# Edge gate of a graph network: which engine makes the one-hots, the sums over types and the last step

## The chip, the cores and the metric

The kernel runs on one core of one Trainium2 chip. The metric is the device time of one execution in microseconds; it is measured several times and the median counts. The profile shows one execution, with the engines TensorE (PE, and PEld for its weight loads), VectorE (DVE), ScalarE (ACT), GpSimd (POOL) and SyncE (SP).

## The reference

Four graph layers are applied in turn to x (100,000 nodes x 48 features), over 25,000 edges sorted by dst. After each, x becomes layernorm(x + layer(x)). Layers 0 to 2 gather rows over the edges, sum them per node, and layers 1 and 2 multiply by a 48x48 matrix. The change touches only what layer 3 needs of each edge, the gate:

```
gate = silu(edge_attr @ W1.T + b1) @ W2.T + b2          # edge_attr: 40 values an edge, gate: 48
adapt_logit = sum(emb[z[src]] * (emb[z[dst]] @ adaptW.T))  # z: a node's type, one of 119
gate = gate + adapt_logit
msg = gate * h[dst] * (cw * node_vec[dst])              # cw: a cosine cutoff of the edge's distance
```

None of the gate depends on what the layers before make of x, so the kernel computes it early.

## The kernel before, in words

Edges lie as 128 partitions x 196 columns. They are worked on in NBLK = 7 blocks of R = 28 columns, each block in 7 groups of 4 columns (512 edges), 49 groups in all. The kernel is a row of stages; each engine has its own program, in an order written out by hand, and engines meet by semaphores only. Six of the seven blocks are turns of a loop on each engine, the seventh is written out behind the loop.

The stage of the change runs beside the gathering of layer 1: GpSimd gathers rows of y_table into one of two halves of `ring`, 14 indirect DMAs a half (L431). ScalarE takes each half over in `take_terms` (L557, L545 and L548: copies into `sub` and into `mask`), VectorE runs a scan over it in `summed` (L1223), and ScalarE copies the sums back in `give_back` (L567). In each block ScalarE does this twice, at fixed places of its program: `take_terms` ahead of group 0, `give_back` and `take_terms` behind group 2, `give_back` behind group 6.

The gate of group g takes these steps:

- VectorE (L1379, in `one_hots`) compares the types of the four columns with 0..119 and writes one-hot matrices of src and of dst (`ohs`, `ohd`, bf16, 128x480 each), one group ahead.
- TensorE transposes the src one-hots into PSUM in bf16 (L950, four matmuls against `identb`), and ScalarE copies them to `zT` (L689, 120x512).
- TensorE multiplies zT by the 120x120 table of all pairs of types, in three bf16 parts (L962, twelve matmuls), which leaves the row of src's type for each edge.
- TensorE multiplies the edge attributes by W1 (L967), ScalarE makes silu of it into h1T (L696), and TensorE multiplies that by W2 (L972).
- VectorE multiplies L962's result by `ohd` (L1392), sums over the types into `lg` (L1394), adds it to L972's result (L1396) and multiplies by `t1`, the edge's factor, into `GX` (L1399).

TensorE's order in a group is L962, L967, L950 of the next group, a wait for silu, L972. TensorE may begin L962 of a group when the results of two groups before are used up (`mlp_used`). ScalarE's order is silu (L696), copy of the next zT (L689), and, at the places named, the transfers of the ring.

When the last group is through, VectorE goes on with `carries` (L1259 and behind), which waits for the last `give_back`; from it follow the rows that GpSimd scatters in the next stage.

Of the kernel before, what the change touches and what calls it, by code (L numbers as in the profile page):

```python
# [6 lines left out]
P = 128  # L7
D = 48
# [28 lines left out]
BF16 = mybir.dt.bfloat16  # L37
# [32 lines left out]
@contextmanager  # L70
def loop(eng, times, per):

    with eng.Fori(0, times) as i:
        before = {c: c.n for c in per}
        for c, k in per.items():
            c.turn = i * (k * c.step)
        yield i
        for c, k in per.items():
            assert c.n - before[c] == k * c.step, (c.sem, c.n - before[c], k * c.step)
            c.turn = 0  # L80
    for c, k in per.items():
        c.n = before[c] + times * k * c.step

def bass_gnn(nc, A, OUT):
    ALU, ACT, X = mybir.AluOpType, mybir.ActivationFunctionType, mybir.AxisListType.X
    ctx = ExitStack()
    with ctx:
        def sb(name, shape, dt=F32):
            return ctx.enter_context(nc.sbuf_tensor(name, shape, dt))
# [25 lines left out]
        def blk(table, k, w=D):  # L115
# [5 lines left out]
        GX = sb("GX", [P, CE, RW - D])  # L121
# [5 lines left out]
        sq = sb("sq", [P, 2, R, D])  # L127
# [26 lines left out]
        t1 = sb("t1", [P, CE])  # L154
# [3 lines left out]
        identb = sb("identb", [P, P], BF16)  # L158
# [48 lines left out]
        h1T = doflat[0:D + 1, 512:1024]  # L207
        va, vb = (doflat[:, 1100 + k * SORT_C:1100 + (k + 1) * SORT_C] for k in range(2))
        zT = doflat[0:Z, 0:256].bitcast(BF16)
        prod = sq[:, :, :, :].rearrange("p h c d -> p (h c d)")[:, 1700:1700 + 4 * Z].rearrange("p (c z) -> p c z", z=Z)  # L210
        gsum = doflat[:, 2400:2400 + 4 * D].rearrange("p (c d) -> p c d", d=D)
        lg = sb("lg", [P, 4])
        iotaz = sb("iotaz", [P, Z], BF16)
        restT = sb("restT", [D + 1, P])
        ew = t1[:, :]
# [20 lines left out]
            "mlp_ld0", "mlp_ld1", "mlp_ld2", "mlp_ld3", "mlp_free", "hots", "mlp_t", "mlp_a", "mlp_o", "mlp_g",  # L236
            "mlp_used",
            "rec_ready", "rec_st", "srt_ready", "srt_st", "srt_ld",
            "rb_st0", "rb_st1", "rb_ld0", "rb_ld1", "ring_read", "h2_ready", "h2_st", "by_src")}
        FROM_DMA = ("look", "g_ld", "g_fill", "g_st", "consts", "edges", "ea48", "xa_ld0", "xa_ld1", "ld0", "ld1",  # L240
                    "st0", "st1", "fill0", "fill1", "sc0", "sc1", "mlp_ld0", "mlp_ld1", "mlp_ld2", "mlp_ld3", "rec_st",
                    "srt_st", "srt_ld", "rb_st0", "rb_st1", "rb_ld0", "rb_ld1", "h2_st")
# [1 line left out]
        def views(*names):  # L244
            return [Count(S[n], 16 if n in FROM_DMA else 1) for n in names]
# [285 lines left out]
        def _(act):  # L531
            own, = views("act")
# [151 lines left out]
            mt, = views("mlp_t")  # L684
            mfree = S["mlp_free"]

            def one_hots():
                act.wait_ge(mt.sem, mt.up())
                nc.scalar.activation(zT, psO[0][0:Z, 0:256].bitcast(BF16), ACT.Copy).then_inc(S["mlp_a"], 1)  # L689

            def factors(i, last=False):
                take_terms(2 * i, 0)
                for g in range(R // 4):
                    act.wait_ge(mt.sem, mt.up())
                    act.sem_inc(mfree, 1)
                    nc.scalar.activation(h1T[0:D, :], psA[0:D, :], ACT.Silu, bias=bm1[:, 0:1]).then_inc(S["mlp_a"], 1)  # L696
                    if not (last and g == R // 4 - 1):
                        one_hots()
                    if g == 2:
                        give_back(2 * i, 0)  # L700
                        take_terms(2 * i + 1, 1)
                give_back(2 * i + 1, 1)

            one_hots()
            with loop(act, NBLK - 1, {mt: 2 * R // 4, fill[0]: H, fill[1]: H, spread: 6, scanned: 2, returned: 2}) as i:
                factors(i)
            factors(NBLK - 1, True)

# [128 lines left out]
        def _(pe):  # L837
# [104 lines left out]
            hots, ma, mused = views("hots", "mlp_a", "mlp_used")  # L942
            mld = views("mlp_ld0", "mlp_ld1", "mlp_ld2", "mlp_ld3")

            def one_hots(g):

                pe.wait_ge(hots.sem, hots.up())
                pe.sem_inc(S["pe_turns"], 1)
                for j in range(4):
                    last = T.transpose(psO[0][0:Z, 0:256].bitcast(BF16)[:, j * P:(j + 1) * P],  # L950
                                       ohs[:, OH[g], j, :], identb[:, :])
                last.then_inc(S["mlp_t"], 1)

            def factors(last_block=False):
                for g in range(R // 4):
                    bank = (psB, psC, psB, psC, psB, psC, psO[1])[g]
                    pe.wait_ge(ma.sem, ma.up())
                    pe.wait_ge(mused.sem, mused.up())
                    pe.sem_inc(S["pe_turns"], 1)
                    for j in range(4):  # L960
                        for part in range(3):
                            last = T.matmul(bank[:, j * Z:(j + 1) * Z], zT[:, j * P:(j + 1) * P], logit[:, part, :],  # L962
                                            start=part == 0, stop=part == 2)
                    last.then_inc(S["mlp_o"], 1)
                    pe.wait_ge(mld[g % 4].sem, mld[g % 4].up())
# [8 lines left out]
                    last.then_inc(S["mlp_g"], 1)  # L974

            one_hots(0)
            with loop(pe, NBLK - 1, {hots: R // 4, mld[0]: 2, mld[1]: 2, mld[2]: 2, mld[3]: 1, ma: 2 * R // 4,
                                     mused: R // 4}) as i:
                factors()
            factors(True)  # L980

            flip()
            flip_back(0)
# [17 lines left out]
        def _(dve):  # L1001
# [34 lines left out]
            V.memset(mask[:, :, 0:1], 0.0).then_inc(own.sem, own.add())  # L1036
            V.memset(MG[:, 0:1, :], 0.0).then_inc(own.sem, own.add())
            dve.wait_ge(S["consts"], 16 * 17)
            one(V.tensor_scalar(c2e[:, :], c2e[:, :], 2.0, None, ALU.add))
            one(V.tensor_scalar(rows[:, 0, :], rows[:, 0, :], 0.0, None, ALU.max))  # L1040
            one(V.tensor_reduce(mu[:, 0, 0:1], rows[:, 0, :], X, ALU.add))
# [332 lines left out]
            mo, mg = views("mlp_o", "mlp_g")  # L1374

            def one_hots(slot, g):

                for oh, types in ((ohs, zbs), (ohd, zbd)):
                    V.tensor_tensor(oh[:, OH[g], :, :], down(iotaz[:, :], 4), along(types[:, bass.ds(slot, 4)], Z),  # L1379
                                    ALU.is_equal).then_inc(own.sem, own.add())  # L1380
                dve.wait_ge(own.sem, own.now())
                dve.sem_inc(S["hots"], 1)

            def factors(i, last=False):
                for g in range(R // 4):
                    if not (last and g == R // 4 - 1):
                        one_hots(i * R + 4 * (g + 1), (g + 1) % (R // 4))
                    if g in (0, 4):
                        summed(g // 4)
                    c4 = bass.ds(i * R + 4 * g, 4)  # L1390
                    dve.wait_ge(mo.sem, mo.up())
                    one(V.tensor_tensor(prod, (psB, psC, psB, psC, psB, psC, psO[1])[g][:, 0:4 * Z].rearrange(  # L1392
                        "p (c z) -> p c z", z=Z), ohd[:, OH[g], :, :], ALU.mult))
                    one(V.tensor_reduce(lg[:, :], prod, X, ALU.add))  # L1394
                    dve.wait_ge(mg.sem, mg.up())
                    one(V.tensor_tensor(gsum, (psG, psT[1], psG, psT[1], psG, psT[1], psT[0])[g][:, 0:4 * D].rearrange(  # L1396
                        "p (c d) -> p c d", d=D), along(lg[:, :]), ALU.add))
                    dve.sem_inc(S["mlp_used"], 1)
                    one(V.tensor_tensor(GX[:, c4, 0:D], gsum, along(t1[:, c4]), ALU.mult))  # L1399

            one_hots(0, 0)
            with loop(dve, NBLK - 1, {own: 6 * R // 4, mo: R // 4, mg: R // 4, spread: 6}) as i:
# [265 lines left out]
```

## Time and profile before

| | |
|---|---|
| time, median of 3 runs | 3074.62 us (3070.11 to 3076.99) |
| the profiled execution | 3070.04 us, its span 3068.2 us |
| VectorE busy | 2023.5 us, 66% |
| GpSimd busy | 2043.5 us, 67% |
| TensorE matmuls busy | 745.3 us, 24% |
| ScalarE busy | 636.9 us, 21% |

Busy time is a share of the whole span, an average over stages with different limits. The stage of the change, from 1056 to 1356 us, is under a tenth of the span. In a timeline a row gives the start and length of an instruction and, in brackets, how long its engine was idle before it and what ended that.

### The profile page before, as it was taken

Reading aid. Unit: us, or ns where it says so; the run is one execution under the profiler, and the core shown is the slowest. Engines: PE = TensorE matmul, PEld = TensorE weight load, DVE = VectorE, ACT = ScalarE, POOL = GpSimd, SP = SyncE. Lnnn points to the kernel's source line nnn. Section 1 sums busy time; section 2 is a strip of 40 time slices with the busy share of each in tenths; the row PEclk is TensorE's granted clock in tenths of the full one; section 3 lists DMA queues with packets and bytes.
Section 4 is the critical chain, followed back from the end, with each engine's and each line's share of the span. In section 5 each row is a group of like instructions: output and inputs, shape, how many; then the busy total and the mean of one; then the engine's idle time right before and its main releaser. Section 6 shows DMA issues by size and latency. Waiting matters only on the chain. (4 is left out here: it accounts for less than half of the span.)

```text
span 3068.2 us, 19614 instructions
## 1 busy us (share of the span) xinstructions
PE 745.3 (24%) x3478; PEld 536.4 (17%) x3478; DVE 2023.5 (66%) x2590; ACT 636.9 (21%) x1034; POOL 2043.5 (67%) x1894
## 2 busy tenths in 40 slices
PE   5710000004777599972220000005200000000000
PEld 1100000004666455552220000005200000000000
DVE  7988987687767655654374058774598698656551
ACT  0011221112333333321110022221122223211110
POOL 4777777604777777706777277776677777637776
PEclk9955555556656555555555555555555555555555
DMA  3297576502434211100039933441222222100000
GB/s 115 42 321 241 183 244 226 187 0 82 135 125 148 68 31 30 30 13 13 15 27 78 75 107 108 136 121 50 60 75 81 60 76 76 49 11 14 15 14 14
DMA packets 154307, 267.94 MB, mean 87 GB/s; under 512 B 87656, under 2 KB 112314, under 8 KB 154146
## 3 DMA queue, kind: packets, MB, share of 16 engines
q1 hardware_dynamic: 92786, 198.90, 23.3%
q0 software_dynamic: 56448, 44.04, 8.4%
q10 hardware_dynamic: 5040, 24.69, 2.2%
q14 instruction: 27, 0.22, 0.0%
q8 instruction: 6, 0.10, 0.0%
HBM read 135.62 MB, written 137.21 MB: 89 GB/s over the span
## 5 line engine op out<-in xcount | busy, mean ns | idle before, releaser
L1286 DVE TENSOR_REDUCE var<-sq 128x28 f32<-128x1344 f32 x119 | 181.1, 1551 | 171.9 <-ACT sq L584 171.7
L847 PE MATMUL psG<-ident,tail 128*49 128x128 f32 x10 | 4.5, 446 | 1158.2 <-DVEq L1029 1158.2
L431 POOL DMA_INDIRECT ring<-edge_records,idx x196 | 233.4, 1191 | 70.0 <-issue 59.5
L431 POOL DMA_INDIRECT ring<-h_by_src,idx x196 | 226.7, 1156 | 70.3 <-issue 59.2
L471 POOL DMA_INDIRECT out<-sumb,idx x196 | 227.3, 1160 | 68.9 <-issue 57.3
L431 POOL DMA_INDIRECT ring<-x_table,idx x196 | 224.8, 1147 | 70.1 <-issue 58.3
L471 POOL DMA_INDIRECT x_table<-sumb,idx x196 | 219.4, 1120 | 74.4 <-issue 56.6
L431 POOL DMA_INDIRECT ring<-xa_table,idx x196 | 220.5, 1125 | 70.6 <-issue 58.7
L471 POOL DMA_INDIRECT y_table<-sumb,idx x196 | 216.6, 1105 | 68.4 <-issue 56.9
L584 ACT ACTIVATE sq<-du 128x1344 f32<-128x1344 f32 x126 | 164.7, 1320 | 434.4 <-DVE du L1280 409.0
L431 POOL DMA_INDIRECT ring<-y_table,idx x196 | 208.4, 1064 | 69.3 <-issue 57.6
L431 POOL DMA_INDIRECT ring<-in_xaux,idx x196 | 195.8, 999 | 70.3 <-issue 58.4
L847 PEld LDWEIGHTS psG<-ident,tail 128*49 128x49 f32 x10 | 1.6, 157 | 1160.5 <-DVEq L1029 1143.0
L423 POOL COPY idx<-put 128x14 int32 (+1 forms) x42 | 29.5, 703 | 260.5 <-ACT sumb L611 260.5
L861 PE MATMUL psT<-ident,din 128*96 128x128 f32 x392 | 94.5, 390 | 309.7 <-DMA din<-x_table 309.7
L876 PE MATMUL psO<-w1b,hT 97*128 97x96 f32 x504 | 104.2, 380 | 159.7 <-ACT hT L603 159.6
L603 ACT ACTIVATE hT<-psT 96x512 f32<-96x512 f32 (+1 forms) x168 | 88.0, 535 | 259.2 <-PE psT L861 259.2
L876 PEld LDWEIGHTS psO<-w1b,hT 97*128 97x128 f32 x504 | 98.0, 291 | 166.3 <-ACT hT L603 166.1
L861 PEld LDWEIGHTS psT<-ident,din 128*96 128x96 f32 x392 | 71.8, 197 | 312.7 <-DMA din<-x_table 311.0
L1223 DVE TENSOR_TENSOR_SCAN sumb<-mask,sub 128x720 f32<-128x720 bf16 x56 | 92.8, 1657 | 27.9 <-ACT mask L548 23.3
L1277 DVE TENSOR_REDUCE mu<-du 128x28 f32<-128x1344 f32 x70 | 106.1, 1549 | 3.0
L1280 DVE SCALAR_TENSOR_TENSOR du<-mu,du 128x1344 f32<-128x1344 f32 x70 | 106.6, 1555 | 1.4
(285 smaller groups left out, 3104.3 us busy)
## 6 DMA issues: line engine op xcount, KB each, us to landing
din<-in_xaux SPq DMA_DIRECT2D x56, 728.0 KB, 5.8
x_table<-do SPq DMA_DIRECT2D x56, 672.0 KB, 3.8
din<-x_table SPq DMA_DIRECT2D x56, 672.0 KB, 5.7
xa_table<-din SPq DMA_DIRECT2D x28, 728.0 KB, 3.8
y_table<-GX SPq DMA_DIRECT2D x28, 672.0 KB, 5.7
out<-do SPq DMA_DIRECT2D x28, 672.0 KB, 3.7
records_by_src<-ring ACTq DMA_DIRECT2D x14, 693.0 KB, 3.6
GX<-records_by_src ACTq DMA_DIRECT2D x14, 693.0 KB, 4.1
```

Source lines behind the costliest of these rows:

```text
L423: nc.gpsimd.tensor_copy(idx[:, h, :], of[:, bass.ds(c * H, H)]).then_inc(own.sem, own.add())
L431: pool.indirect_dma_start(ring[:, h, t, 0:w], None, table, bass.IndirectOffsetOnAxis(ap=idx[:, h, t:t + 1], axis=0), **skip).then_inc(fill ...
L471: pool.indirect_dma_start(table, bass.IndirectOffsetOnAxis(ap=idx[:, h, t:t + 1], axis=0), stage[:, h, t, :], None, bounds_check=last_row, ...
L584: nc.scalar.activation(sq[:, h, :, :], u, ACT.Square).then_inc(S["squared"], 1)
L603: nc.scalar.activation(hT[0:96, g % 2, 0:w], psT[g % 2][0:96, 0:w], ACT.Copy).then_inc(S["hT_ready"], 1)
L847: T.transpose(psG[0:D + 1, 0:P], tail[:, :], ident[:, :]).then_inc(S["pe_done"], 1)
L861: last = T.transpose(psT[g % 2][0:96, j * P:(j + 1) * P], rows_of[:, (4 * g + j) * 96:(4 * g + j + 1) * 96], ident[:, :])
L876: last = T.matmul(psO[k % 6][:, j * 96:(j + 1) * 96], hT[0:97, g % 2, j * P:(j + 1) * P], weights[:, :], start=True, stop=True)
L1223: return V.tensor_tensor_scan(sums_row[:, part], mask_row, terms_row[:, part], 0.0, ALU.mult, ALU.add)
L1277: V.tensor_reduce(mu[:, h, :], x, X, ALU.add).then_inc(own.sem, own.add())
L1280: V.scalar_tensor_tensor(u, along(mu[:, h, :]), -1.0 / D, x, ALU.mult, ALU.add).then_inc(S["centered"], 1)
L1286: V.tensor_reduce(var[:, h, :], sq[:, h, :, :], X, ALU.add).then_inc(S["var_ready"], 1)
```

## The change

VectorE keeps the one-hots of dst and the product with them. The rest of its part in the gate goes to ScalarE, and the one-hots of src are made in another way:

- TensorE no longer transposes one-hots: it multiplies a column of types, repeated 120 times (a stride of zero), by the identity, so that each of 120 PSUM rows holds the 128 types of a column, in fp32.
- ScalarE makes the one-hot from it in two steps: |type - p| for partition p (`place_z` is -p), to bf16 `away`, and then Relu(1 - |type - p|) into zT. The second waits for the first.
- ScalarE sums the product over types with four Copies, one a column, each with `accum_out` into one element of `lg`.
- VectorE copies four elements of t1 and multiplies the sums by them, into `lg` 4 to 7.
- ScalarE writes GX with four Identities, one a column of 48, with `scale` = t1 and `bias` = sum x t1, reading L972's result from PSUM.

All of this (`gates`) stands in ScalarE's program between the one-hots of the next group and the transfers of the ring. Three semaphores are new: `mlp_p` (product made), `mlp_l` (sums made), `mlp_x` (factors made).

```diff
             def one_hots():
                 act.wait_ge(mt.sem, mt.up())
-                nc.scalar.activation(zT, psO[0][0:Z, 0:256].bitcast(BF16), ACT.Copy).then_inc(S["mlp_a"], 1)
+                nc.scalar.activation(away, psO[0][0:Z, :], ACT.Abs, bias=place_z[0:Z, 0:1]).then_inc(own.sem, own.add())
+                act.wait_ge(own.sem, own.now())
+                nc.scalar.activation(zT, away, ACT.Relu, bias=zT_one[0:Z, 0:1], scale=-1.0).then_inc(S["mlp_a"], 1)
+
+            def gates(i, g):
+                act.wait_ge(mp.sem, mp.up())
+                for j in range(4):
+                    nc.scalar.activation(prod[:, j, :], prod[:, j, :], ACT.Copy, accum_out=lg[:, j:j + 1]
+                                         ).then_inc(own.sem, own.add())
+                act.wait_ge(own.sem, own.now())
+                act.sem_inc(S["mlp_l"], 1)
+                act.wait_ge(mx.sem, mx.up())
+                act.wait_ge(mg.sem, mg.up())
+                for j in range(4):
+                    nc.scalar.activation(GX[:, bass.ds(i * R + 4 * g + j, 1), 0:D].rearrange("p c d -> p (c d)"),
+                                         (psG, psT[1], psG, psT[1], psG, psT[1], psT[0])[g][:, j * D:(j + 1) * D],
+                                         ACT.Identity, bias=lg[:, 4 + j:5 + j], scale=lg[:, 8 + j:9 + j]
+                                         ).then_inc(own.sem, own.add())
+                act.wait_ge(own.sem, own.now())
+                act.sem_inc(S["mlp_used"], 1)
 
             def factors(i, last=False):
...
                     if not (last and g == R // 4 - 1):
                         one_hots()
+                    gates(i, g)
                     if g == 2:
                         give_back(2 * i, 0)
                         take_terms(2 * i + 1, 1)
...
-            def one_hots(g):
-
-                pe.wait_ge(hots.sem, hots.up())
-                pe.sem_inc(S["pe_turns"], 1)
+            def one_hots(slot):
+
                 for j in range(4):
-                    last = T.transpose(psO[0][0:Z, 0:256].bitcast(BF16)[:, j * P:(j + 1) * P],
-                                       ohs[:, OH[g], j, :], identb[:, :])
+                    last = T.matmul(psO[0][0:Z, j * P:(j + 1) * P], zbs[:, bass.ds(slot + j, 1)].broadcast_to([P, Z]),
+                                    identb[:, :], start=True, stop=True)
                 last.then_inc(S["mlp_t"], 1)
...
             def one_hots(slot, g):
-
-                for oh, types in ((ohs, zbs), (ohd, zbd)):
-                    V.tensor_tensor(oh[:, OH[g], :, :], down(iotaz[:, :], 4), along(types[:, bass.ds(slot, 4)], Z),
-                                    ALU.is_equal).then_inc(own.sem, own.add())
-                dve.wait_ge(own.sem, own.now())
-                dve.sem_inc(S["hots"], 1)
+                one(V.tensor_tensor(ohd[:, OH[g], :, :], down(iotaz[:, :], 4), along(zbd[:, bass.ds(slot, 4)], Z),
+                                    ALU.is_equal))
...
                     dve.wait_ge(mo.sem, mo.up())
-                    one(V.tensor_tensor(prod, (psB, psC, psB, psC, psB, psC, psO[1])[g][:, 0:4 * Z].rearrange(
-                        "p (c z) -> p c z", z=Z), ohd[:, OH[g], :, :], ALU.mult))
-                    one(V.tensor_reduce(lg[:, :], prod, X, ALU.add))
-                    dve.wait_ge(mg.sem, mg.up())
-                    one(V.tensor_tensor(gsum, (psG, psT[1], psG, psT[1], psG, psT[1], psT[0])[g][:, 0:4 * D].rearrange(
-                        "p (c d) -> p c d", d=D), along(lg[:, :]), ALU.add))
-                    dve.sem_inc(S["mlp_used"], 1)
-                    one(V.tensor_tensor(GX[:, c4, 0:D], gsum, along(t1[:, c4]), ALU.mult))
+                    V.tensor_tensor(prod, (psB, psC, psB, psC, psB, psC, psO[1])[g][:, 0:4 * Z].rearrange(
+                        "p (c z) -> p c z", z=Z), ohd[:, OH[g], :, :], ALU.mult).then_inc(S["mlp_p"], 1)
+                    dve.wait_ge(ml.sem, ml.up())
+                    one(V.tensor_copy(lg[:, 8:12], t1[:, c4]))
+                    V.tensor_tensor(lg[:, 4:8], lg[:, 0:4], lg[:, 8:12], ALU.mult).then_inc(S["mlp_x"], 1)
```

## Rows read from the trace of the kernel before

**Rows 1.** Busy time of the engines in two stretches of the stage (name order PE, PEld, DVE, ACT, POOL)
```profile
1312.00:1356.00 44.00, 40.26 (x183) 25.53 (x182) 25.61 (x47) 15.22 (x22) 0.00 (x0) 0.50 0.03 9
1056.00:1356.00 300.00, 276.40 (x1253) 175.56 (x1253) 177.45 (x306) 116.13 (x160) 193.15 (x191) 0.50 0.15 27
```

**Rows 2.** Timeline of one steady group: start, length, engine, line, names, [idle before]
```profile
1192.70 0.68 ACT L696 ACTIVATE do<-psA,bm 48x512 f32<-48x512 f32 x1 [4.82 <-PE psA L967]
1193.29 0.58 ACT L689 ACTIVATE do<-psO 120x512 bf16<-120x512 bf16 x1
1193.44 1.94 PE L972 MATMUL psT<-wm,do 49*128 49x48 f32 x8 [0.25 <-ACT do L696]
1195.31 1.38 PE L962 MATMUL psB<-logit,do 120*128 120x120 bf16 x12
1195.49 0.36 DVE L1396 TENSOR_TENSOR do<-psT,lg 128x192 f32<-128x192 f32 x1 [2.03 <-PE psT L972]
1196.14 0.36 DVE L1399 TENSOR_TENSOR GX<-do,t 128x192 f32 x1 [0.29 <-DVE do L1396]
1196.62 1.94 PE L967 MATMUL psA<-din,wm 40*48 40x512 f32 x2
1198.49 0.68 PE L950 MATMUL psO<-identb,du 128*120 128x128 bf16 x4
1198.68 0.68 ACT L696 ACTIVATE do<-psA,bm 48x512 f32<-48x512 f32 x1 [4.82 <-PE psA L967]
```

**Rows 3.** Timeline of ScalarE, the ring's transfer behind group 2 of a block
```profile
1199.74 1.32 ACT L567 ACTIVATE MG<-sumb 128x672 f32 x1
1201.10 1.43 ACT L557 ACTIVATE sub<-ring 128x672 f32<-128x672 f32 x1
1202.74 0.29 ACT L545 ACTIVATE sub<-MG 128x48 f32 x1 [0.21 <-ACT sub L557]
1202.89 0.75 ACT L548 ACTIVATE mask<-cont 128x672 bf16 x1
1204.66 0.68 ACT L696 ACTIVATE do<-psA,bm 48x512 f32<-48x512 f32 x1 [1.02 <-PE psA L967]
```

**Rows 4.** Timeline of ScalarE, from the last group of a block to the next block
```profile
1178.88 0.68 ACT L696 ACTIVATE do<-psA,bm 48x512 f32<-48x512 f32 x1 [4.82 <-PE psA L967]
...
1181.58 1.28 ACT L557 ACT_TABLE_LOAD   x1 [0.31 <-ACT MG L567]
...
1185.43 1.28 ACT L696 ACT_TABLE_LOAD   x1
1186.72 0.68 ACT L696 ACTIVATE do<-psA,bm 48x512 f32<-48x512 f32 x1
```

**Rows 5.** Timeline, silu of the first and last group, and VectorE behind the stage
```profile
1055.48 0.68 ACT L696 ACTIVATE do<-psA,bm 48x512 f32<-48x512 f32 x1
1351.91 0.68 ACT L696 ACTIVATE do<-psA,bm 48x512 f32<-48x512 f32 x1 [4.82 <-PE psA L967]
1355.61 0.18 DVE L1259 COPY tail<-MG 128x48 f32<-128x48 f32 x1
1355.71 0.14 DVE L1260 COPY tail<-cnt 128x1 f32<-128x1 f32 x1
```

**Rows 6.** Groups of ScalarE's instructions, whole span: count, busy us, mean ns, idle before
```profile
L590 ACT ACTIVATE std<-var,lneps 128x28 f32<-128x28 f32 x91 | 28.1, 315 | 80.9 <-DVE var L1286 80.5
L590 ACT ACTIVATE std<-var,lneps,c2s 128x28 f32<-128x28 f32 x28 | 11.5, 409 | 20.6 <-DVE var L1286 19.8 <-issue 0.8
L576 ACT ACTIVATE nv<-ring 128x14 f32 x14 | 2.9, 210 | 0.0
L617 ACT ACTIVATE t<-t 128x196 f32<-128x196 f32 x5 | 1.8, 366 | 14.6 <-DVEq L1025 14.6
```

**Rows 7.** Group of VectorE's instructions between 1056 and 1356 us
```profile
L1394 DVE TENSOR_REDUCE lg<-sq 128x4 f32<-128x480 f32 x49 | 32.0, 653 | 1.7
```

**Rows 8.** Page: granted TensorE clock in 40 slices of the span, in tenths
```profile
PEclk9955555556656555555555555555555555555555
```

More of the change, by code:

```diff
@@ L209, in bass_gnn @@
         zT = doflat[0:Z, 0:256].bitcast(BF16)
+        away = sq[:, :, :, :].rearrange("p h c d -> p (h c d)")[0:Z, 2200:2200 + 256].bitcast(BF16)
         prod = sq[:, :, :, :].rearrange("p h c d -> p (h c d)")[:, 1700:1700 + 4 * Z].rearrange("p (c z) -> p c z", z=Z)
         gsum = doflat[:, 2400:2400 + 4 * D].rearrange("p (c d) -> p c d", d=D)
-        lg = sb("lg", [P, 4])
+        lg = sb("lg", [P, 12])
+        place_z = sb("place_z", [P, 1])
+        zT_one = sb("zT_one", [P, 1])
         iotaz = sb("iotaz", [P, Z], BF16)
@@ L238, in bass_gnn @@
             "rec_ready", "rec_st", "srt_ready", "srt_st", "srt_ld",
-            "rb_st0", "rb_st1", "rb_ld0", "rb_ld1", "ring_read", "h2_ready", "h2_st", "by_src")}
+            "rb_st0", "rb_st1", "rb_ld0", "rb_ld1", "ring_read", "h2_ready", "h2_st", "by_src", "mlp_p", "mlp_l", "mlp_x")}
         FROM_DMA = ("look", "g_ld", "g_fill", "g_st", "consts", "edges", "ea48", "xa_ld0", "xa_ld1", "ld0", "ld1",
@@ L685, in _ @@
             mfree = S["mlp_free"]
+            mp, mx, mg = views("mlp_p", "mlp_x", "mlp_g")
             def one_hots():
                 act.wait_ge(mt.sem, mt.up())
-                nc.scalar.activation(zT, psO[0][0:Z, 0:256].bitcast(BF16), ACT.Copy).then_inc(S["mlp_a"], 1)
+                nc.scalar.activation(away, psO[0][0:Z, :], ACT.Abs, bias=place_z[0:Z, 0:1]).then_inc(own.sem, own.add())
[17 more added lines that the diff above has]
+                act.sem_inc(S["mlp_used"], 1)
             def factors(i, last=False):
@@ L704, in _ @@
             one_hots()
-            with loop(act, NBLK - 1, {mt: 2 * R // 4, fill[0]: H, fill[1]: H, spread: 6, scanned: 2, returned: 2}) as i:
+            with loop(act, NBLK - 1, {own: 9 * R // 4, mp: R // 4, mx: R // 4, mg: R // 4, mt: 2 * R // 4, fill[0]: H, fill[1]: H, spread: 6, scanned: 2, returned: 2}) as i:
                 factors(i)
@@ L943, in _, with factors @@
             mld = views("mlp_ld0", "mlp_ld1", "mlp_ld2", "mlp_ld3")
-            def one_hots(g):
-                pe.wait_ge(hots.sem, hots.up())
-                pe.sem_inc(S["pe_turns"], 1)
+            def one_hots(slot):
                 for j in range(4):
-                    last = T.transpose(psO[0][0:Z, 0:256].bitcast(BF16)[:, j * P:(j + 1) * P],
-                                       ohs[:, OH[g], j, :], identb[:, :])
+                    last = T.matmul(psO[0][0:Z, j * P:(j + 1) * P], zbs[:, bass.ds(slot + j, 1)].broadcast_to([P, Z]),
+                                    identb[:, :], start=True, stop=True)
                 last.then_inc(S["mlp_t"], 1)
-            def factors(last_block=False):
+            def factors(i, last_block=False):
                 for g in range(R // 4):
@@ L968, in factors @@
                     if not (last_block and g == R // 4 - 1):
-                        one_hots((g + 1) % (R // 4))
+                        one_hots(i * R + 4 * (g + 1))
                     pe.wait_ge(ma.sem, ma.up())
@@ L974, in factors @@
                     last.then_inc(S["mlp_g"], 1)
+            pe.wait_ge(hots.sem, hots.up())
             one_hots(0)
-            with loop(pe, NBLK - 1, {hots: R // 4, mld[0]: 2, mld[1]: 2, mld[2]: 2, mld[3]: 1, ma: 2 * R // 4,
+            with loop(pe, NBLK - 1, {mld[0]: 2, mld[1]: 2, mld[2]: 2, mld[3]: 1, ma: 2 * R // 4,
                                      mused: R // 4}) as i:
-                factors()
-            factors(True)
+                factors(i)
+            factors(NBLK - 1, True)
             flip()
@@ L1038, in _ @@
             dve.wait_ge(S["consts"], 16 * 17)
+            V.memset(zT_one[:, :], 1.0).then_inc(own.sem, own.add())
+            one(V.tensor_scalar(place_z[:, :], pos[:, 0:1], -1.0 / SORT_C, None, ALU.mult))
             one(V.tensor_scalar(c2e[:, :], c2e[:, :], 2.0, None, ALU.add))
@@ L1373, in _ @@
             dve.sem_inc(S["mlp_used"], 2)
-            mo, mg = views("mlp_o", "mlp_g")
+            dve.sem_inc(S["hots"], 1)
+            mo, ml = views("mlp_o", "mlp_l")
             def one_hots(slot, g):
-                for oh, types in ((ohs, zbs), (ohd, zbd)):
-                    V.tensor_tensor(oh[:, OH[g], :, :], down(iotaz[:, :], 4), along(types[:, bass.ds(slot, 4)], Z),
-                                    ALU.is_equal).then_inc(own.sem, own.add())
-                dve.wait_ge(own.sem, own.now())
-                dve.sem_inc(S["hots"], 1)
+                one(V.tensor_tensor(ohd[:, OH[g], :, :], down(iotaz[:, :], 4), along(zbd[:, bass.ds(slot, 4)], Z),
+                                    ALU.is_equal))
             def factors(i, last=False):
@@ L1391, in factors @@
                     dve.wait_ge(mo.sem, mo.up())
-                    one(V.tensor_tensor(prod, (psB, psC, psB, psC, psB, psC, psO[1])[g][:, 0:4 * Z].rearrange(
-                        "p (c z) -> p c z", z=Z), ohd[:, OH[g], :, :], ALU.mult))
-                    one(V.tensor_reduce(lg[:, :], prod, X, ALU.add))
-                    dve.wait_ge(mg.sem, mg.up())
-                    one(V.tensor_tensor(gsum, (psG, psT[1], psG, psT[1], psG, psT[1], psT[0])[g][:, 0:4 * D].rearrange(
-                        "p (c d) -> p c d", d=D), along(lg[:, :]), ALU.add))
-                    dve.sem_inc(S["mlp_used"], 1)
-                    one(V.tensor_tensor(GX[:, c4, 0:D], gsum, along(t1[:, c4]), ALU.mult))
+                    V.tensor_tensor(prod, (psB, psC, psB, psC, psB, psC, psO[1])[g][:, 0:4 * Z].rearrange(
[3 more added lines that the diff above has]
+                    V.tensor_tensor(lg[:, 4:8], lg[:, 0:4], lg[:, 8:12], ALU.mult).then_inc(S["mlp_x"], 1)
             one_hots(0, 0)
-            with loop(dve, NBLK - 1, {own: 6 * R // 4, mo: R // 4, mg: R // 4, spread: 6}) as i:
+            with loop(dve, NBLK - 1, {own: 2 * R // 4, mo: R // 4, ml: R // 4, spread: 6}) as i:
                 factors(i)
```

## The prediction

> **What bounds the kernel now.** I read the page for the whole, then the busy time by stretches to find what the change touches, then the timeline of one group, and last the two places where ScalarE does other work. The stage takes 300 of 3068 us; in it matmuls are busy 276 us at a granted clock of 0.50 (1.2 GHz), VectorE 177 and ScalarE 116 [rows 1]. GpSimd issues nothing in the last 44 us [rows 1]: its gathers are through early, so they don't set the end.
>
> The steady group shows why. One silu starts at 1192.70 and the next at 1198.68, 5.98 us apart. Between them TensorE works through: silu to L972 0.74 us, L972 to L962 1.87, L962 to L967 1.31, L967 to the next silu 2.06. L950 starts only 0.19 us ahead of that silu and lies beside it. ScalarE is idle 4.82 us in each group and always waits for L967; VectorE waits 2.03 us for L972 [rows 2]. So TensorE sets the pace, VectorE has room, and ScalarE has 4.82 us that cost nothing.
>
> ScalarE's ring transfers use that room. Behind group 2 they run from 1199.74 to 1203.64 (3.90 us), and ScalarE still idles 1.02 us before silu: no loss [rows 3]. Between blocks, two table loads come on top (a turn of the loop begins with a Copy and then needs silu's set again): silu to silu is 7.84 us, 1.86 above the pace [rows 4]; less the 1.06 at which L567 follows silu [rows 2, 3], the transfer with its loads takes 6.78. This occurs 5 times; into the seventh block, written out behind the loop, there are no table loads and no loss. The check: 48 intervals from first to last silu make 296.43 us [rows 5], and 48 x 5.98 + 5 x 1.86 = 296.3. The model accounts for the stage.
>
> **What is removed.** From VectorE, per group: a one-hot (about 0.65 like its twin), the sum of 0.65 [rows 7], and L1396 and L1399 of 0.36 each [rows 2], 2.0 us, or 99 us over 49 groups. It hides wholly behind TensorE: I cost it at nothing, gain or loss. TensorE no longer waits for VectorE's one-hots, but L950 had no wait for them in rows 2 either, and it isn't on the chain. Its new form is again four matmuls of 128 columns; I take it as the same 0.68. If the four changed addresses or the repeated column made it twice as long, 0.5 us a group would first come out of the 4.82 that ScalarE idles; the bound of this term is 0 to 25 us, and I take 0, as L967 before it gives the sequencer 1.87 us to run ahead.
>
> **What is added to ScalarE, per group.** Times from one silu's start to the moment ScalarE is ready for the next:
>
> 1. Silu 0.68, the next starting 0.59 behind it (0.09 overlap) [rows 2].
> 2. Abs on 120x512 with a bias from memory: like silu, 0.68. It lies between 0.58 (L689, no such operand) and 0.68 [rows 2]. Then ScalarE waits for its own result, 0.21 as between L557 and L545 [rows 3]. Relu the same 0.68, less 0.09. ScalarE stands at 2.07. TensorE needs zT only at L962, 2.61 after silu: still in time.
> 3. Four Copies of 128x120: between 210 ns for 14 elements and 366 for 196 [rows 6] by length 0.30, with overlap 0.21 apart. No row shows a Copy that gives its sum. Handing the sum out costs between nothing (inside the Copy) and another short instruction that waits for the Copy and takes 0.21 to 0.30. I take 0.21, as the shortest ScalarE row is [rows 6]: 3 x 0.42 + 0.51 = 1.77. ScalarE stands at 3.84. With nothing it is 0.93, and 3.00.
> 4. The round to VectorE: own wait 0.21, VectorE's copy 0.14 [rows 5], its own wait 0.29 [rows 2], its product 0.14 (128x4, taken like that copy), 0.1 to get back: 0.9. Between 0.45 (0.14 twice and little waiting) and 1.2. ScalarE can't do anything else meanwhile. It stands at 4.72; L972 has finished by then (2.68 after silu).
> 5. Four Identities of 128x48 from PSUM with scale and bias from memory: 409 ns for 28 elements with two such operands, 315 with one [rows 6]; 20 more elements make 0.43, and 0.33 apart: 1.42. Addresses that change with the loop may space them up to 0.5; without cost for the operands they are 0.2 apart. Own wait 0.2. ScalarE is ready at 6.33.
>
> Low ends together give 4.1 us (1.76 to the end of the one-hots, 0.93, 0.45, 0.89 and 0.1), high ends 8.0 (2.1, 2.4, 1.2, 2.0, 0.3).
>
> At step 5 a rule speaks against the change: for add and multiply use VectorE, not ScalarE, says the Trainium skill (ScalarE: Activation LUTs, Rules for kernel authors), with VectorE up to about three times faster in bf16. Here L1396 and L1399 take 0.72 us in fp32 for what costs ScalarE 1.42, a factor of two; the sum doesn't use the rule, since VectorE's time is off the path.
>
> **What this does to the pace.** The ready time A of 6.33 stands against 5.98 that TensorE needs:
>
> - 35 plain intervals: 6.33 - 5.98 = 0.35 each, 12.3 us.
> - 7 transfers behind group 2, and the one into the seventh block: they come behind `gates`, so nothing hides them. ScalarE needs 6.33 + 3.85 = 10.18 instead of 5.98: 4.2 x 8 = 33.6 us.
> - 5 block changes with table loads: 6.33 + 6.78 = 13.11 instead of 7.84: 5.27 x 5 = 26.3 us.
> - The end: the last silu to VectorE's L1259 is 3.70 us [rows 5]; now `gates` and then a `give_back` of 1.33 come between, 6.3 + 1.33 + 0.1: 4.0 us more.
>
> TensorE can't recoup after a delay: it waits with L972 for silu and then has its 5.98 us again. VectorE's scan (1.66 us) behind a transfer is over before ScalarE asks for the product, except in the written-out block, under half a us. The start doesn't move, since the first silu waits for the first gathered rows either way. Sum: 76 us. All later work hangs on `carries`, and GpSimd has long been idle, so the delay reaches the end in full. On the profiled execution: 3070.0 + 76 = 3146; the median lies 4.6 us above that execution, which gives **3151 us**.
>
> **Rivals.**
>
> *A: the short instructions are cheap.* The sum comes with the Copy, the waits are short, A is 4.1 to 5.0 and plain groups stay at 5.98. For: ScalarE's short instructions overlap. Against: three dependent steps cross engines. The transfers still lose their cover: at 4.1, 8 x 1.97 + 5 x 3.04 + 1.8 = 33 us; at 5.0, 8 x 2.87 + 5 x 3.94 + 2.7 = 45. Time 3108 to 3120.
>
> *B: ScalarE is dearer than I think,* A 7.5 to 8: at 8.0, 35 x 2.02 + 8 x 5.87 + 5 x 6.94 + 5.7 = 158, time 3233; at 7.5, 134, time 3208.
>
> *C: the change isn't what it says: table loads in every group.* If Abs, Relu or Identity lay in another set than silu, each group would load twice, 2.57 us, on A: about 35 x 2.92 + 8 x 6.8 + 5 x 5.3 + 6.6 = 190 (between blocks the two loads exist already), 3265 us. Against: L689 follows silu with no load [rows 2]. That is a Copy, the other functions aren't seen. By the Trainium skill (ScalarE: Activation LUTs, Table sets: the hidden batching unit) cheap functions such as relu, abs, copy and identity are in every set, and this case wouldn't occur.
>
> *D: faster.* TensorE's clock is granted at its higher level, 2.4 GHz, in this stage. Its 5.23 us a group halve and ScalarE alone sets the pace: 35A + 8(A + 3.85) + 5(A + 6.78) = 48A + 64.7 against 296.4. Below A = 4.83 the stage is shorter than before; at 4.1 it is 261.5, and with the tail 33 us less: 3042. For: the clock is at 0.9 in the first two slices [rows 8]. Against: 0.50 throughout a stage with TensorE 92% busy [rows 1], and A would have to be at its low end as well. At my A the higher clock would still end slower (368 us).
>
> **How the numbers follow.** Forecast (A 5.0 to 7.5, 3120 to 3208) 0.76; A 0.12; B 0.05; C 0.04; D 0.03, of which a third would land about even. Range 3112 to 3208: it leaves out half of A's lower part, B, C and D. A measurement tells about 0.2% (6 us) from no change. Slower 0.97, same 0.01, faster 0.02.
>
> **What would show it.** In the profile after: ScalarE idle before silu near zero in place of 4.82, and released by its own work; silu to silu 6.3 in plain groups, about 10.2 with a transfer, 13 between blocks; TensorE idle before L972; VectorE's busy time about 85 us lower with no gain from it; table loads still 6 and 6. I am wrong in the mechanism if plain intervals stay 5.98 and transfers cost nothing, in the size if the handing out of the sum isn't a fifth of a us; and wrong in sign if silu to silu falls under 5.98.

## The result, and the profile after

The changed kernel takes 3118.91 us (median of 7 runs, 3117.82 to 3126.0), beside 3073.14 us for the kernel before (8 runs). The ratio is 1.0155, 95% interval 1.0144 to 1.0167: 48 us slower, 44 to 51. Forecast were 3151 us and a range of 3112 to 3208. The direction holds and the time is in the range, but the forecast loss of 76 us was more than half as large again as the real one.

The profiled execution has a span of 3116.4 us, 48.2 more than before. First, busy time by stretches of the changed kernel; the columns are the length, then busy time and count of PE, PEld, DVE, ACT and POOL, then TensorE's granted clock, the DMA share and GB/s. They answer to [rows 1].

```profile
1056.00:1398.00 342.00, 273.71 (x1242) 173.06 (x1241) 98.74 (x204) 267.36 (x781) 187.41 (x190) 0.50 0.13 24
1350.00:1398.00 48.00, 40.06 (x182) 25.29 (x182) 13.52 (x29) 37.86 (x114) 0.77 (x1) 0.50 0.04 10
```

TensorE has the same work (273.71 us busy, 276.40 before) at the same clock, spread over 42 us more. VectorE has shed 79 us, ScalarE has taken on 151. GpSimd is again through long before the stage ends, and so can't take up the delay.

Now the timeline of the changed kernel, with the rows that answer to [rows 2 to 5]: a steady group, the change of a block, the transfer behind group 2, and the end.

```profile
1190.27 0.68 ACT L720 ACTIVATE do<-psA,bm 48x512 f32<-48x512 f32 x1 [0.86 <-PE psA L990]
1190.85 0.67 ACT L694 ACTIVATE sq<-psO,place_z 120x512 bf16<-120x512 f32 x1
1191.55 0.72 ACT L696 ACTIVATE do<-sq,zT_one 120x512 bf16<-120x512 bf16 x1
1192.18 0.29 ACT L701 ACTIVATE sq<-sq 128x120 f32<-128x120 f32 x1
1192.37 0.19 ACT L701 ACTIVATION_READ_ACCUMULATOR sq<-sq 128x1 f32 x1
1192.47 0.29 ACT L701 ACTIVATE sq<-sq 128x120 f32<-128x120 f32 x1
...
1193.23 0.18 ACT L701 ACTIVATION_READ_ACCUMULATOR sq<-sq 128x1 f32 x1
1193.60 0.17 DVE L1418 COPY lg<-t 128x4 f32 x1 [4.17 <-ACTq L704]
1193.80 0.16 DVE L1419 TENSOR_TENSOR lg<-lg 128x4 f32<-128x4 f32 x1
...
1194.10 1.24 ACT L708 ACTIVATE GX<-psT,lg 128x48 f32 x4 [0.69 <-DVE lg L1419]
...
1196.05 0.68 PE L973 MATMUL psO<-identb,du 128*120 128x128 bf16 x4
1196.25 0.68 ACT L720 ACTIVATE do<-psA,bm 48x512 f32<-48x512 f32 x1 [0.91 <-PE psA L990]
...
1201.59 1.34 ACT L570 ACTIVATE MG<-sumb 128x672 f32 x1 [0.27 <-ACT GX L708]
...
1203.36 1.28 ACT L560 ACT_TABLE_LOAD   x1 [0.42 <-ACT MG L570]
...
1207.21 1.28 ACT L720 ACT_TABLE_LOAD   x1
...
1208.51 0.68 ACT L720 ACTIVATE do<-psA,bm 48x512 f32<-48x512 f32 x1
...
1209.24 1.94 PE L995 MATMUL psG<-wm,do 49*128 49x48 f32 x8 [6.53 <-ACT do L720]
...
1220.47 0.68 ACT L720 ACTIVATE do<-psA,bm 48x512 f32<-48x512 f32 x1 [0.90 <-PE psA L990]
...
1225.81 1.34 ACT L570 ACTIVATE MG<-sumb 128x672 f32 x1 [0.27 <-ACT GX L708]
...
1229.60 0.67 ACT L720 ACTIVATE do<-psA,bm 48x512 f32<-48x512 f32 x1
...
1230.32 1.94 PE L995 MATMUL psT<-wm,do 49*128 49x48 f32 x8 [3.38 <-ACT do L720]
...
1397.81 0.68 ACT L720 ACTIVATE do<-psA,bm 48x512 f32<-48x512 f32 x1 [1.11 <-PE psA L990]
...
1400.59 1.24 ACT L708 ACTIVATE GX<-psT,lg 128x48 f32<-128x48 f32 x4 [0.96 <-PE psT L995]
1401.95 1.34 ACT L570 ACTIVATE MG<-sumb 128x672 f32<-128x672 f32 x1
...
1403.33 0.18 DVE L1285 COPY tail<-MG 128x48 f32<-128x48 f32 x1 [3.25 <-issue]
```

Read it from silu to silu (now L720). In the steady group it is 1190.27 to 1196.25, again 5.98 us, and ScalarE still idles 0.91 ahead of silu, released by TensorE: a plain group costs nothing. With a transfer behind it the interval is 9.13 (1220.47 to 1229.60), at a block change 12.26 (1196.25 to 1208.51); silu then has no idle time, and it is TensorE that waits, 3.38 and 6.53 us, for silu. Before, the same intervals were 5.98 and 7.84 [rows 3, 4].

That accounts for all but half a microsecond. From first to last silu there are 343.3 us against 296.4: five block changes give 22.0 of the 46.9, seven transfers behind group 2 give 21.8 (six of 9.13 to 9.27 and, in the written-out block, one of 8.69), the one into the seventh block 3.2. The end, last silu to L1285, takes 5.52 instead of 3.70: +1.8. The first silu comes 1.0 earlier. Together 47.7 of the span's 48.2.

### The profile page after: what moved, and what is told of

It reads as the page before. It is cut to its first block and busy times, and to the rows that moved or that the text cites. A ratio compares the mean times of both kernels' runs of the same rounds, so it can differ in the third digit from the quotient of the medians.

```text
span 3116.4 us, 20447 instructions
## 1 busy us (share of the span) xinstructions
PE 753.7 (24%) x3478; PEld 543.8 (17%) x3478; DVE 1944.9 (62%) x2494; ACT 794.3 (25%) x1671; POOL 2033.2 (65%) x1894
## 5 line engine op out<-in xcount | busy, mean ns | idle before, releaser
L474 POOL DMA_INDIRECT x_table<-sumb,idx x196 | 227.2, 1159 | 70.8 <-issue 56.2
L426 POOL COPY idx<-put 128x14 int32 (+1 forms) x42 | 19.8, 471 | 271.3 <-ACT sumb L614 271.3
L1418 DVE COPY lg<-t 128x4 f32 (+1 forms) x49 | 10.3, 210 | 200.4 <-ACTq L704 200.4
```

The costliest lines, as they stand in the source:

```text
L426: nc.gpsimd.tensor_copy(idx[:, h, :], of[:, bass.ds(c * H, H)]).then_inc(own.sem, own.add())
L474: pool.indirect_dma_start(table, bass.IndirectOffsetOnAxis(ap=idx[:, h, t:t + 1], axis=0), stage[:, h, t, :], None, bounds_check=last_row, ...
L1418: one(V.tensor_copy(lg[:, 8:12], t1[:, c4]))
```

## Experiments

The theory (cover): TensorE's chain of 5.98 us sets the pace; ScalarE's work is free as long as it is ready for the next silu by then, and what the change costs is the cover of the ring's transfers. Two rivals: the loss goes with ScalarE's added busy time wherever it falls (share), or it comes from the new crossings between ScalarE and VectorE (handover). Ratios below are to the kernel before, timed beside each kernel on the same chip.

**Only the new one-hots** (`e1_onehots_only`): the changed kernel without `gates`, with the four gate steps of VectorE as before.

```diff
-                    gates(i, g)
...
-                    V.tensor_tensor(prod, ...).then_inc(S["mlp_p"], 1)
-                    dve.wait_ge(ml.sem, ml.up())
-                    one(V.tensor_copy(lg[:, 8:12], t1[:, c4]))
-                    V.tensor_tensor(lg[:, 4:8], lg[:, 0:4], lg[:, 8:12], ALU.mult).then_inc(S["mlp_x"], 1)
+                    one(V.tensor_tensor(prod, ...))
+                    one(V.tensor_reduce(lg[:, 0:4], prod, X, ALU.add))
+                    dve.wait_ge(mg.sem, mg.up())
+                    one(V.tensor_tensor(gsum, ..., along(lg[:, 0:4]), ALU.add))
+                    dve.sem_inc(S["mlp_used"], 1)
+                    one(V.tensor_tensor(GX[:, c4, 0:D], gsum, along(t1[:, c4]), ALU.mult))
```

> The one-hots of src in the new way (type rows by TensorE, Abs and Relu on ScalarE); sums and last step stay on VectorE. Cover theory: a plain group has TensorE's pace of 5.98 us and pays nothing while ScalarE is ready in time; only a transfer of the ring behind the group pays what sticks out. ScalarE reaches the transfer 1.95 us behind silu instead of 1.06, so behind group 2 1.95 + 3.85 = 5.80 < 5.98: nothing; between blocks 1.95 + 6.78 - 7.84 = 0.9, five times: +4 to +5 us. Share theory: the loss goes with ScalarE's added busy time, 40 of 157 us, so a quarter of 48: +12 us. Silu to silu behind group 2: 5.98 (cover), over 6.7 (share).

Measured: 1.0012 (1.0003 to 1.0022), some +4 us. Timeline of ScalarE at a block change of this kernel:

```profile
1178.73 0.68 ACT L703 ACTIVATE do<-psA,bm 48x512 f32<-48x512 f32 x1 [3.97 <-PE psA L972]
...
1180.65 1.33 ACT L570 ACTIVATE MG<-sumb 128x672 f32 x1
...
1187.55 0.68 ACT L703 ACTIVATE do<-psA,bm 48x512 f32<-48x512 f32 x1
```

The transfer begins 1.92 us behind silu, the interval is 8.82, and behind group 2 it stays 5.98. Two activations in place of one in all 49 groups, and only five intervals pay. The share theory's +12 is out.

**Only the gate steps** (`e2_gates_only`): the changed kernel with the one-hots of before on VectorE, TensorE and ScalarE.

```diff
-                nc.scalar.activation(away, psO[0][0:Z, :], ACT.Abs, bias=place_z[0:Z, 0:1]).then_inc(own.sem, own.add())
-                act.wait_ge(own.sem, own.now())
-                nc.scalar.activation(zT, away, ACT.Relu, bias=zT_one[0:Z, 0:1], scale=-1.0).then_inc(S["mlp_a"], 1)
+                nc.scalar.activation(zT, psO[0][0:Z, 0:256].bitcast(BF16), ACT.Copy).then_inc(S["mlp_a"], 1)
...
```

> One-hots as in the kernel before (VectorE makes them, ScalarE copies zT), sums and last step on ScalarE as in the changed kernel. Cover theory: ScalarE is ready 4.5 us behind silu instead of 5.34, so 8 x (4.5 + 3.85 - 5.98) + 5 x (4.5 + 6.78 - 7.84) + 2 = 19 + 17 + 2: +38 us. The two halves then add up to 42 and not to 48, as there is a threshold. Share theory: 48 - 12, +36 and no gap between sum and whole. Plain groups 5.98 by both.

Measured: 1.0124 (1.0107 to 1.014), +38 us. Intervals 5.98, 8.31 and 11.42. ScalarE's timeline, a transfer behind group 2:

```profile
1215.21 0.68 ACT L718 ACTIVATE do<-psA,bm 48x512 f32<-48x512 f32 x1 [1.74 <-PE psA L990]
...
1219.72 1.34 ACT L570 ACTIVATE MG<-sumb 128x672 f32 x1 [0.27 <-ACT GX L706]
...
1223.52 0.67 ACT L718 ACTIVATE do<-psA,bm 48x512 f32<-48x512 f32 x1
```

With the first half that makes 42, against 48 for both; the gap is of the size expected for a threshold, but the intervals of the ratios are too wide to prove it alone. The profiles show it better: from first to last silu the halves add 4.8 and 35.9 us, 40.7 together, and the whole change adds 46.9.

**Only the sums** (`e3_sums_only`): the last step goes back to VectorE.

```diff
-                act.wait_ge(mx.sem, mx.up())
-                act.wait_ge(mg.sem, mg.up())
-                for j in range(4):
-                    nc.scalar.activation(GX[...], ..., ACT.Identity, bias=lg[:, 4 + j:5 + j], scale=lg[:, 8 + j:9 + j])
...
-                    one(V.tensor_copy(lg[:, 8:12], t1[:, c4]))
-                    V.tensor_tensor(lg[:, 4:8], lg[:, 0:4], lg[:, 8:12], ALU.mult).then_inc(S["mlp_x"], 1)
+                    dve.wait_ge(mg.sem, mg.up())
+                    one(V.tensor_tensor(gsum, ..., along(lg[:, 0:4]), ALU.add))
+                    dve.sem_inc(S["mlp_used"], 1)
+                    one(V.tensor_tensor(GX[:, c4, 0:D], gsum, along(t1[:, c4]), ALU.mult))
```

> The changed kernel with the last step (add and multiply into GX) back on VectorE; ScalarE doesn't wait for VectorE within a group any more. Cover theory: ScalarE is ready 3.4 us behind silu, so 8 x (3.4 + 3.85 - 5.98) + 5 x (3.4 + 6.78 - 7.84) = 10 + 12: +22 us. Handover theory (the loss is ScalarE's wait for VectorE's factors, with the eight crossings it brings): the wait is gone, +0 to +8 us.

Measured: 1.0064 (1.0047 to 1.008), +20 us. Intervals 5.98, 7.26 and 10.35. ScalarE no longer waits for VectorE's factors (it still waits for the product, without idle time), and 40% of the loss is still there.

**The load without the change** (`e5_load_before`): idle work on ScalarE in the kernel before.

```diff
                     if not (last and g == R // 4 - 1):
                         one_hots()
+                    for _ in range(5):
+                        nc.scalar.activation(<488 unused columns of sq>, din[:, 1, 800:800 + 488], ACT.Copy
+                                             ).then_inc(own.sem, own.add())
+                        act.wait_ge(own.sem, own.now())
```

> The kernel before, and in each group behind the zT copy five idle Copies of 128x488 on ScalarE, each waiting for itself, some 4.0 us, that nobody reads or waits for. ScalarE is ready about 5.2 us behind silu, as in the changed kernel, with no new meeting of engines and VectorE's work as before. Cover theory: the loss of the changed kernel comes back, 8 x (5.2 + 3.85 - 5.98) + 5 x (5.2 + 6.78 - 7.84) + tail = 25 + 21 + 1: +45 us, plain groups 5.98. Handover theory: no new handover, +0 to +10 us.

Measured: 1.0115 (1.0098 to 1.0132), +35 us. Its ScalarE timeline, a block change and a plain group:

```profile
1192.05 0.68 ACT L696 ACTIVATE do<-psA,bm 48x512 f32<-48x512 f32 x1 [1.75 <-PE psA L971]
...
1193.11 3.17 ACT L700 ACTIVATE sq<-din 128x488 f32<-128x488 f32 x5
1196.48 1.35 ACT L567 ACTIVATE MG<-sumb 128x672 f32 x1 [0.20 <-ACT sq L700]
...
1203.40 0.68 ACT L696 ACTIVATE do<-psA,bm 48x512 f32<-48x512 f32 x1
...
1209.38 0.68 ACT L696 ACTIVATE do<-psA,bm 48x512 f32<-48x512 f32 x1 [1.75 <-PE psA L971]
```

Most of the loss comes back with no new meeting of engines: the handover theory's +0 to +10 is out. It is 10 us less than I expected since the five Copies with their waits took 3.37 us and not 4.0: the transfer begins 4.43 us behind silu, not 5.2. With its own ready time r the rule 8 x (r + 3.85 - 5.98) + 5 x (r + 6.78 - 7.84), no term below nothing, gives what the silus of this kernel show:

```
kernel                    silu to transfer   rule    first to last silu, against 296.4
only one-hots                   1.92         +4.3    301.2   +4.8
only sums                       3.42        +22.1    318.8  +22.4
idle load                       4.43        +35.3    332.4  +36.0
only gate steps                 4.51        +36.3    332.4  +35.9
changed kernel                  5.34        +47.1    343.3  +46.9
```

(r is read in the timelines as silu to L567/L570.) Five kernels with different work agree with one rule to within 0.7 us: what the ScalarE work is makes no difference, only when it ends.

**More on top** (`e4_more_after`): one more idle Copy in the changed kernel, behind `gates`.

```diff
                     gates(i, g)
+                    for _ in range(1):
+                        nc.scalar.activation(<230 unused columns of sq>, din[:, 1, 800:800 + 230], ACT.Copy
+                                             ).then_inc(own.sem, own.add())
+                        act.wait_ge(own.sem, own.now())
```

> The changed kernel, and behind the last step of each group one idle Copy of 128x230 on ScalarE that waits for itself, some 0.5 us (49 of them, 25 us in all). Cover theory: in plain groups ScalarE idles 0.7 to 0.9 us ahead of silu and takes it for nothing; it costs at 13 transfers and the end only: 14 x 0.5 = 7 us over the changed kernel, +54 over the kernel before, silu to silu 5.98, about 9.7 and 12.8. If ScalarE's work counted in full: +25 over the changed kernel, +73, plain groups 6.5.

Measured: 1.0178 (1.0161 to 1.0195), +54 us. ScalarE's timeline, a plain group:

```profile
1214.55 0.39 ACT L725 ACTIVATE sq<-din 128x230 f32<-128x230 f32 x1
1215.34 0.68 ACT L720 ACTIVATE do<-psA,bm 48x512 f32<-48x512 f32 x1 [0.39 <-PE psA L994]
```

The idle time ahead of silu shrinks from 0.91 to 0.39 and plain intervals stay 5.98 (but for one of 6.36 in the first block and one of 6.07 in the last); with transfers they are 9.6 to 9.7 (9.12 in the written-out block) and 12.7. The same half microsecond is free or paid almost in full, by its place.

**VectorE relieved** (`e10_less_vector`), and nothing else: the sum over types, in the kernel before, leaves out 108 of the 120 products.

```diff
-                    one(V.tensor_reduce(lg[:, :], prod, X, ALU.add))
+                    one(V.tensor_reduce(lg[:, :], prod[:, :, 0:12], X, ALU.add))
```

> The kernel before, with VectorE's sum over types taken over 12 of the 120 products only (the rest of the sum is left out), so that VectorE works about 0.5 us less in each of the 49 groups. If VectorE's time is covered by TensorE: no change within 2 us, silu to silu 5.98, VectorE only waits longer for L972. If relief of VectorE were worth its time: -25 us.

Measured: 0.9995 (0.9984 to 1.0005), no change. VectorE's timeline:

```profile
1195.73 0.20 DVE L1394 TENSOR_REDUCE lg<-sq 128x4 f32<-128x48 f32 x1
1198.43 0.36 DVE L1396 TENSOR_TENSOR do<-psG,lg 128x192 f32<-128x192 f32 x1 [2.49 <-PE psG L972]
```

Of the 0.65 us of the sum 0.45 are gone, and VectorE's wait for L972 has grown from 2.03 [rows 2] to 2.49. Relieving VectorE, as the change does, is worth nothing here.

**What does move the stage.** If TensorE's chain is the bound, its order is the lever (`e6_pe_order`), on the kernel before:

```diff
                     bank = (psB, psC, psB, psC, psB, psC, psO[1])[g]
+                    pe.wait_ge(mld[g % 4].sem, mld[g % 4].up())
+                    pe.sem_inc(S["pe_turns"], 1)
+                    T.matmul(psA[0:D, :], wm1[:, :], eaT[g], start=True, stop=True).then_inc(S["mlp_t"], 1)
                     pe.wait_ge(ma.sem, ma.up())
                     pe.wait_ge(mused.sem, mused.up())
...
                     last.then_inc(S["mlp_o"], 1)
-                    pe.wait_ge(mld[g % 4].sem, mld[g % 4].up())
-                    pe.sem_inc(S["pe_turns"], 1)
-                    T.matmul(psA[0:D, :], wm1[:, :], eaT[g], start=True, stop=True).then_inc(S["mlp_t"], 1)
```

> The kernel before with one thing moved on TensorE: L967 (W1) ahead of L962 (the table of types), so that L962 runs while ScalarE makes silu. If TensorE's chain sets the pace, the 0.74 us from silu to L972 are hidden behind L962, L950 follows, and a group takes 1.87 + 1.31 + 1.87 + about 0.55 = 5.6 in place of 5.98: 48 x 0.4 = 19 us less, -14 to -20 (a part may be lost where transfers lose cover). If TensorE isn't the bound: no change within 2 us.

Measured: 0.9935 (0.9919 to 0.9952), -20 us. ScalarE's timeline, a transfer behind group 2:

```profile
1190.07 0.68 ACT L696 ACTIVATE do<-psA,bm 48x512 f32<-48x512 f32 x1 [3.23 <-PE psA L959]
1191.73 0.60 ACT L689 ACTIVATE do<-psO 120x512 bf16<-120x512 bf16 x1 [0.97 <-PE psO L950]
1192.22 1.33 ACT L567 ACTIVATE MG<-sumb 128x672 f32 x1
...
1196.03 0.67 ACT L696 ACTIVATE do<-psA,bm 48x512 f32<-48x512 f32 x1
...
1201.03 0.68 ACT L696 ACTIVATE do<-psA,bm 48x512 f32<-48x512 f32 x1 [3.23 <-PE psA L959]
```

Plain groups take 5.48 us. The new order costs some cover, which I had not seen: L950 now comes later, ScalarE waits 0.97 for it, and the transfer begins 2.15 us behind silu, not 1.06. The interval with it is 5.96; the next is 5.00, so in this order TensorE makes such a small delay good.

And the table loads (`e7_act_unrolled`), on the kernel before:

```diff
-            with loop(act, NBLK - 1, {mt: 2 * R // 4, fill[0]: H, fill[1]: H, spread: 6, scanned: 2, returned: 2}) as i:
-                factors(i)
+            for i in range(NBLK - 1):
+                factors(i)
```

> The kernel before with ScalarE's loop of this stage written out seven times, so that no turn begins with unknown tables. If the two table loads are what sticks out between blocks: no loads, five intervals of 7.84 become 5.98: -9 us. If something else at the turn of the loop costs the 1.86, it stays.

Measured: 0.9969 (0.9957 to 0.998), -9.5 us; first to last silu 287.3 us, 9.1 less. All intervals but one are 5.98, and of the stage's twelve table loads one is left. ScalarE's timeline at a block change, where [rows 4] had the loads:

```profile
1236.62 1.33 ACT L567 ACTIVATE MG<-sumb 128x672 f32<-128x672 f32 x1
1237.98 1.45 ACT L557 ACTIVATE sub<-ring 128x672 f32<-128x672 f32 x1
...
1241.53 0.68 ACT L696 ACTIVATE do<-psA,bm 48x512 f32<-48x512 f32 x1 [1.10 <-PE psA L967]
```

**Both edits together** (`e8_both`), the diffs above on the kernel before.

> Both of these edits on the kernel before: TensorE's new order and ScalarE's loop written out. The transfers still fit (1.06 + 3.85 = 4.9 under 5.6). Both savings together, -19 and -9 and some more as the loads stuck out more at a shorter pace: -26 to -30 us against the kernel before, a stage of 49 groups at 5.6 without steps.

Measured: 3035.76 us against 3060.67 for the kernel before on that chip, 0.9912 (0.9896 to 0.9929), -27 us: faster than both kernels of this study. Its timeline:

```profile
1181.50 1.94 PE L959 MATMUL psA<-din,wm 40*48 40x512 f32 x2
...
1183.37 1.38 PE L965 MATMUL psB<-logit,do 120*128 120x120 bf16 x12
...
1183.56 0.68 ACT L696 ACTIVATE do<-psA,bm 48x512 f32<-48x512 f32 x1 [3.23 <-PE psA L959]
...
1184.54 0.64 PE L950 MATMUL psO<-identb,du 128*120 128x128 bf16 x4
...
1185.11 1.94 PE L972 MATMUL psG<-wm,do 49*128 49x48 f32 x8
...
1186.98 1.94 PE L959 MATMUL psA<-din,wm 40*48 40x512 f32 x2
...
1187.72 1.43 ACT L557 ACTIVATE sub<-ring 128x672 f32<-128x672 f32 x1 [0.68 <-DMA ring<-y_table,idx]
```

In these groups TensorE goes through without a stop, 5.48 us a group; silu runs beside L965. In this profile ScalarE waits at transfers for rows of the ring to land, here 0.68 us, 11.3 us in all. From that I infer that the gathers of GpSimd come near to being the bound and that not much more is to be had from the gate; no run tests it.

**The change with both edits** (`e9_after_both`), the same diffs on the changed kernel.

> The changed kernel with the two edits that made the kernel before faster (TensorE's L967 ahead of L962, ScalarE's loop of the stage written out). Cover theory: plain groups go to 5.5 us, ScalarE being ready at about 5.0 to 5.3; the 13 transfers still stand bare, silu to silu about 8.7, and TensorE gets back about 0.8 behind each: 35 x 5.5 + 13 x (8.7 - 0.8) = 295 from first to last silu, as the kernel before has (296): -5 to +5 us against the kernel before, and some 25 us slower than the same two edits without the change. If the change's loss were gone once the table loads between blocks are: about as fast as those two edits alone, -25.

Measured: 1.0056 (1.0036 to 1.0076), +17 us: outside what I expected (-5 to +5), and 44 us slower than the same edits without the change (by the two ratios; I expected some 25). From first to last silu it takes 311.6 us, not 295. ScalarE's timeline:

```profile
1194.89 0.30 ACT L701 ACTIVATE sq<-sq 128x120 f32<-128x120 f32 x1 [0.37 <-DVE sq L1415]
...
1198.16 0.68 ACT L720 ACTIVATE do<-psA,bm 48x512 f32<-48x512 f32 x1 [0.20 <-ACT GX L708]
```

Silu is now released by ScalarE's own last Identity: at the shorter pace ScalarE is the bound in most plain groups (silu is released this way 33 times between 1060 and 1360 us), whose intervals vary from 5.1 to 6.1. TensorE has 0.8 us in hand behind a transfer, and since ScalarE sets the pace the groups behind it don't win them back on balance. The intervals with a transfer are 8.8 to 9.4 rather than 8.7; part of it is the wait above, for VectorE's product behind its scan. These two parts (about 0.8 and 0.5 us at each of 13 transfers) make up what lies between 295 and 311.6; I read them in one profile and tested neither by itself.

## Why the prediction was right in direction and too large in size

- **The bound.** TensorE's pace of 5.98 us, the room of ScalarE and VectorE, and the two table loads as the 1.86 us between blocks: shown, by the plain intervals after, by the two edits on TensorE and ScalarE, and by the relieved VectorE.
- **What is removed is worth nothing.** Held: VectorE is 79 us less busy in the stage with no gain (predicted 85 less).
- **L950's new form.** Held: L973 takes 0.68 us as before [rows 2] and stays off the chain.
- **The transfers lose their cover.** Held as the mechanism, 13 intervals and the end, nothing else. The terms: 25.0 us measured against 33.6, 22.0 against 26.3, and 1.8 against 4.0 at the end. With the 12.3 us of the plain groups, which didn't come, and the start, 1.0 earlier, that is the whole excess of the forecast, 28 us.
- **Where it failed: ScalarE's ready time.** I had 6.33 us; the transfer begins 5.34 behind silu, its own wait included. Of the difference 0.7 lies in steps 1 to 3: the four Copies with sum end 3.14 behind silu (the last read of the sum runs from 1193.23 to 1193.41), not 3.84. They start at 1.91 instead of 2.07, as ScalarE's wait between Abs and Relu was 0.03 and not 0.21, and they take 1.23 instead of 1.77. The read of a sum is an instruction of its own of 0.18 to 0.19 us, so I had its existence and length nearly right; but it doesn't wait until the Copy is over. Copies follow each other at 0.29 us with the read between, where I had 0.42. The round to VectorE took 0.69, not 0.9, and the four Identities 1.24, not 1.42. (The working also has a slip of 0.02: 3.84 and 0.9 make 4.74, not 4.72.) The term that was most off is the Copy with its read, which I had added one behind the other.
- **The plain groups.** This is the consequence: 6.33 lay just above 5.98 and 5.34 lies just below, so the term of 12.3 us is zero. The sign that I named for it, ScalarE without idle time ahead of silu and released by its own work, failed: it idles 0.91 and is released by L990. Near a threshold a ready time that is wrong costs nothing in the 35 plain groups on one side, and counts in each of them on the other. Of rival A (A 4.1 to 5.0, plain groups free) the second half came true; the time lies at its edge, 3119 against 3120.
- **The end.** I counted a full 6.3 us of ready time behind the last silu. But the last group makes no next one-hots (`if not (last and g == R // 4 - 1)`), and its Identities wait 0.96 us for L995 rather than for VectorE: L570 starts 4.14 us behind the last silu.
- **Table loads in every group** didn't occur: Abs, Relu, Copy and Identity run in silu's set with none between. The Trainium skill (ScalarE: Activation LUTs, Table sets: the hidden batching unit) says that such functions are in every set, and the trace agrees: 6 loads at L560 and 6 at L720 in the stage, as many as before.
- **The clock** stayed at 0.50, so the faster rival had no ground. In `e8_both` it was 0.50 too, from 1100 to 1300 us, with matmuls busy 195.85 of these 200 us.

## What to carry to other kernels

Before moving work to an idle engine, look at what uses that engine's idle time already: here 13 transfers of 3.9 us (five of them 6.8, with table loads) ran in it, and they became the price while the plain groups cost nothing. Ask also whether the relieved engine was on the chain at all; if its longest wait is for a third engine, as VectorE's for L972, the relief is worth nothing. The order of instructions on the engine that sets the pace, and table loads at a loop's turn, were worth 27 us with no work moved.

## What the runs showed of the hardware that I had not expected

- The read of ScalarE's accumulator is 0.19 us long and starts 0.10 us before the Copy that it belongs to ends; the next Copy starts 0.10 behind the start of the read. In a row, a Copy of 128x120 with its sum costs 0.29 us. Four of them take 1.23 us, where VectorE's one sum took 0.65 [rows 7].
- ScalarE's Identities of 128x48 with scale and bias from memory take 390 ns, a little less than 128x28 takes from SBUF (409 ns [rows 6]), though they have 20 more elements; they follow each other 0.28 us apart. What makes them shorter (the source in PSUM, the function) was not tested.
- A wait of ScalarE for itself costs 0.03 us between Abs and Relu, 0.2 between two Copies of a transfer in the loop [rows 3] and 0.27 between the Identities and a transfer; so chains of dependent activations can be denser than one row suggests. In the written-out block the last wait is 0.11 and the round to VectorE 0.49 in place of 0.69, so the transfer begins 4.98 us behind silu and its interval is 8.69. What makes the waits shorter there was not tested.
